# A new order for the opening of a long-convolution and feed-forward kernel, and for two steps of its repetitions

**Profiler page.** One profiled execution on the slowest core, in us unless ns is written; L12 is line 12 of the kernel. 1 busy time (PEld: TensorE's weight loads), 2 busy tenths in 40 slices (PEclk: granted clock), 3 DMA queues, 4 the chain that ended last, 5 costly groups with the idle time before them and its releaser, 6 DMA issues.

```text
span 194.7 us, 4149 instructions
## 1 busy us (share of the span) xinstructions
PE 184.9 (95%) x1452; PEld 179.5 (92%) x1452; DVE 156.7 (80%) x392; ACT 102.8 (53%) x239; POOL 109.2 (56%) x119
## 2 busy tenths in 40 slices
PE   7999995999999999999999999999999989999990
PEld 7787995999999999999999999999999989998990
DVE  2669799949998689959997799959996899547853
ACT  3668725682527913694537823693547725741800
POOL 1495999793746736663836645663836345941111
PEclk9999999999999999999999999999999999999998
DMA  6993020000300050000500050000200030010101
GB/s 183 349 408 101 3 108 2 3 2 3 108 0 0 2 151 16 3 0 6 156 3 0 7 161 0 0 3 10 97 3 2 3 108 0 0 57 2 54 3 54
DMA packets 7130, 10.57 MB, mean 54 GB/s; under 512 B 707, under 2 KB 5062, under 8 KB 6854
## 3 DMA queue, kind: packets, MB, share of 16 engines
q1 hardware_dynamic: 7110, 10.31, 16.1%
HBM read 8.21 MB, written 2.10 MB: 53 GB/s over the span
## 4 chain that ended last, share of the span: by engine, by line
PE 79%; DVE 9%; issue 5%; ACT 3%; POOL 2%; POOLq 0%; DVEq 0%; ACTq 0%
PE bank L300 13%; PE bank L439 8%; PE bank L443 8%; PE bank L440 8%; PE bank L380 7%; PE bank L304 7%; PE bank L488 6%; PE bank L489 6%; PE bank L497 6%; PE bank L326 3%; PE bank L431 2%; PE bank L310 2%; DVE acc L749 2%; PE bank L398 1%; POOL rstd L1022 1%
## 5 line engine op out<-in xcount | busy, mean ns | idle before, releaser
L632 ACT ACTIVATE h_f<-bank,cols 128x256 f32<-128x256 f32 x64 | 30.8, 487 | 33.5 <-PE bank L443 33.4
L1015 POOL TENSOR_TENSOR h_lo<-h_f,h_hi 128x512 fp32r<-128x512 f32 x28 | 37.0, 1328 | 11.3 <-ACT h_hi L634 10.5
L1022 POOL TENSOR_TENSOR rstd<-var_eps,mhalf 128x2 f32<-128x2 f32 x15 | 11.0, 734 | 44.4 <-DVE var_eps L831 44.4
L439 PE MATMUL bank<-x1T_hi,w_hi 128*128 128x256 f32 x128 | 33.5, 287 | 0.5 <-ACT x1T_hi L622 0.5
L440 PE MATMUL bank<-x1T_hi,w_lo 128*128 128x256 f32 x128 | 32.8, 281 | 0.0
L488 PE MATMUL bank<-w_hi,h_hi 128*128 128x256 f32 x128 | 32.6, 292 | 0.0
L489 PE MATMUL bank<-w_lo,h_hi 128*128 128x256 f32 x128 | 31.6, 282 | 0.0
L634 ACT ACTIVATE h_hi<-bank,cols 128x256 fp32r<-128x256 f32 x56 | 27.6, 493 | 0.0
L749 DVE SCALAR_TENSOR_TENSOR acc<-bank,cols,acc 128x255 f32<-128x255 f32 (+1 forms) x64 | 26.5, 472 | 0.1
L439 PEld LDWEIGHTS bank<-x1T_hi,w_hi 128*128 128x128 f32 x128 | 24.1, 188 | 0.9 <-ACT x1T_hi L622 0.9
L488 PEld LDWEIGHTS bank<-w_hi,h_hi 128*128 128x128 f32 x128 | 24.1, 188 | 0.4 <-DVE h_hi L898 0.2
(11 more groups left out here) (113 smaller groups left out, 460.8 us busy)
## 6 DMA issues: line engine op xcount, KB each, us to landing
x_f<-u_in SPq DMA_DIRECT2D x8, 256.0 KB, 2.9
w_f<-w_in SPq DMA_DIRECT2D x2, 1024.0 KB, 7.2
u_f<-uT_in SPq DMA_DIRECT2D x7, 256.0 KB, 3.0
out<-r SPq DMA_DIRECT2D x7, 256.0 KB, 3.2
wqkv_f<-wqkvT_in SPq DMA_DIRECT2D x3, 256.0 KB, 2.9
tables<-tables_in SPq DMA_DIRECT2D x1, 320.0 KB, 4.3
ssm<-ssmT_in SPq DMA_DIRECT2D x1, 256.0 KB
h_f<-uT_in SPq DMA_DIRECT2D x1, 256.0 KB, 4.6
```

The source lines that it names most:

```text
L439: pe.matmul(hid(s, g)[:, j, :], w1_hi[:, fs[k]], x1T_hi[:, k, :], start=k == 0, stop=False)
L632: last = act.activation(h_f[:, g, j, :], hid(s, g)[:, j, :], ACT.Gelu_apprx_tanh, bias=bias)
L1015: pool.tensor_tensor(h_lo[:, 2 * g:2 * g + 2, :], h_f[:, g, :, :], h_hi[:, 2 * g:2 * g + 2, :], ALU.subtract).then_inc(h_lo_done, 1)
```

**Old kernel.**

| | before |
|---|---|
| time, median of 3 runs | 197.07 us (196.98 to 198.67) |
| the profiled execution's own time | 196.69 us |
| its span in the trace | 194.7 us |
| TensorE busy | 184.9 us (95%) |
| VectorE busy | 156.7 us (80%) |
| ScalarE busy | 102.8 us (53%) |
| GpSimd busy | 109.2 us (56%) |
| TensorE in the chain that ended last | 79% |

**Computes.**

```python
q, k, v = (u @ W.T + b for each of q, k, v), transposed to (channel, time)
q, k = dwconv3(q), dwconv3(k)                    # causal, 3 taps
kv = k * v
y = irfft(rfft(kv, 512) * rfft(ssm_kernel, 512))[..., :256]
y = (y + kv * D_skip) * q
x1 = layernorm(u + y.T @ Wo.T + bo)
gate = sigmoid(x1 @ router_weight + router_bias)  # all rows are selected
out = layernorm(x1 + gate * (gelu(x1 @ w1 + b1) @ w2 + b2))   # 256 -> 1024 -> 256
```

**Modification.** The first two loads are cut in two and spread over two issuing queues, and the first key projection runs half by half as they land. Sequence 1 is projected in split form (u and the weights split first). On VectorE the first residual comes before the second query convolution. On GpSimd and ScalarE the lists of weight splits are reordered. In the repetitions the inverse transform comes after the whole up-projection, beside the kv transposes, and on VectorE the key convolution and kv precede the sums that make z. The diff, cut to its core:

```diff
...
         ld_u1 = sem("ld_u1")
+        ld_u0 = [sem(f"ld_u0_{n}") for n in range(KD)]
+        ld_wk = [sem(f"ld_wk{n}") for n in range(KD)]
         edge_step, edges_set = sem("edge_step"), sem("edges_set")
...
         def _(sp):
-            sp.dma_start(u_f[:, :, :], uT[0]).then_inc(ld_u, 16)
-            sp.dma_start(wqkv_f[:, 0, :], wqkvT[:, 0, :]).then_inc(ld_wqkv[0], 16)
+            for k in range(KD):
+                sp.dma_start(u_f[:, k, :], uT[0][:, k, :]).then_inc(ld_u0[k], 16)
             sp.dma_start(cols[:, :], cols_in).then_inc(ld_cols, 16)
-            sp.dma_start(wqkv_f[:, 1, :], wqkvT[:, 1, :]).then_inc(ld_wqkv[1], 16)
+            sp.dma_start(skip[:, :], drow).then_inc(ld_ssm, 16)
             sp.dma_start(tables[:, :], tables_in).then_inc(ld_tab, 16)
-            sp.dma_start(skip[:, :], drow).then_inc(ld_ssm, 16)
-            sp.dma_start(ssm[:, :, :], ssmT).then_inc(ld_ssm, 16)
+            sp.dma_start(u1_f, uT[1]).then_inc(ld_u1, 16)
             sp.dma_start(wqkv_f[:, 2, :], wqkvT[:, 2, :]).then_inc(ld_wqkv[2], 16)
-            sp.dma_start(u1_f, uT[1]).then_inc(ld_u1, 16)
             for done, one in started:
...
             def load_u(s):
-                sp.wait_ge(u_hi_done, s)
-                sp.wait_ge(u_lo_done, s)
-                if s == FILL:
+                if s == 2:
                     sp.wait_ge(qkv_ready, 3)
+                else:
+                    sp.wait_ge(u_hi_done, s)
+                    sp.wait_ge(u_lo_done, s)
                 sp.dma_start(u_f[:, :, :], uT[s]).then_inc(ld_u, 16)
...
-            def project32(s, m, e):
-
-                src = (u_f[:, :, :], u1_f)[s]
-                if e == 0:
-                    pe.wait_ge((ld_u, ld_u1)[s], 16)
-                    pe.wait_ge(ld_wqkv[m], 16)
-                    if m == 1:
-                        after(pe, kvT_hi_done, s)
-                    else:
-                        after(pe, conv_step[m // 2], 4 * s)
+            def project32_k():
+
                 for k in range(KD):
-                    last = pe.matmul(projected(s, m, e), wqkv_f[:, m, k * D + e * P:k * D + (e + 1) * P],
-                                     src[:, k, :], start=k == 0, stop=k == KD - 1)
-                if e == 1:
-                    last.then_inc(qkv_ready, 1)
-                elif s == 0 and m < 2:
-                    last.then_inc(half_ready, 1)
-
-            def project(s, which=range(3)):
+                    pe.wait_ge(ld_u0[k], 16)
+                    pe.wait_ge(ld_wk[k], 16)
+                    for e in range(KD):
+                        last = pe.matmul(projected(0, 0, e), wqkv_f[:, 0, k * D + e * P:k * D + (e + 1) * P],
+                                         u_f[:, k, :], start=k == 0, stop=k == KD - 1)
+                        if k == KD - 1:
+                            last.then_inc((half_ready, qkv_ready)[e], 1)
+
+            def project32(m):
+
+                pe.wait_ge(ld_wqkv[m], 16)
+                for e in range(KD):
+                    for k in range(KD):
+                        last = pe.matmul(projected(0, m, e), wqkv_f[:, m, k * D + e * P:k * D + (e + 1) * P],
+                                         u_f[:, k, :], start=k == 0, stop=k == KD - 1)
+                    if e == 0 and m < 2:
+                        last.then_inc(half_ready, 1)
+                last.then_inc(qkv_ready, 1)
+
+            def project(s, which=range(3), parts=range(KD)):
...
                     pe.wait_ge(u_hi_done, s + 1)
-                    if s == FILL:
+                    if s == 1:
                         pe.wait_ge(wqkv_hi_done, m + 1)
...
                             pe.wait_ge(gelu_done, NG * (s - FILL))
-                    for e in range(KD):
+                    for e in parts:
                         es = [slice(k * D + e * P, k * D + (e + 1) * P) for k in range(KD)]
...
                                         for k in range(KD)], late=(u_lo_done, s + 1) if e == 0 else None)
-                    last.then_inc(qkv_ready, 1)
+                    if e == KD - 1:
+                        last.then_inc(qkv_ready, 1)
...
-                pe.wait_ge(w2_hi_done, NG)
-                pe.wait_ge(w2_lo_done, NG)
-                pe.wait_ge(b2_set, 1)
-                pe.wait_ge(sel_set, 1)
                 pe.wait_ge(r2_ready, 2 * s + t + 1)
...
                         pe.wait_ge(gelu_done, NG * s + f // 2 + 1)
+                        if s == t == 0:
+                            pe.wait_ge(w2_hi_done, f // 2 + 1)
+                            pe.wait_ge(w2_lo_done, f // 2 + 1)
                     fs = slice(f * D, (f + 1) * D)
...
+                if s == t == 0:
+                    pe.wait_ge(b2_set, 1)
+                    pe.wait_ge(sel_set, 1)
                 pe.matmul(FFN[t][:, 0, :], sel[:, :], b2_hi[:, :], start=False, stop=True).then_inc(ffn_ready, 1)
...
                     ffn_up_first(i, mid, front)
+                    ffn_up(i, mid, front, pairs=range(2, NG))
                     inverse(i + 1)
-                    ffn_up(i, mid, front, pairs=range(2, NG))
                     transpose_kv(i + 2)
...
             pe.wait_ge(warm_set, 1)
-            keep_warm(bank[2], 8)
-            for e in range(KD):
-                project32(0, 0, e)
-            for e in range(KD):
-                project32(0, 1, e)
+            keep_warm(bank[2], 6)
+            project32_k()
+            project32(1)
             filters(0)
...
             forward32(0)
-            for e in range(KD):
-                project32(0, 2, e)
-            for m in range(2):
-                for e in range(KD):
-                    project32(1, m, e)
+            project32(2)
+            project(1, which=(0, 1))
+            project(1, which=(2,), parts=(0,))
             inverse(0)
-            project32(1, 2, 0)
-            project32(1, 2, 1)
+            project(1, which=(2,), parts=(1,))
             attention_out32(0)
...
             def split_u(s):
-                act.wait_ge(ld_u, 16 * s)
-                if s > FILL:
+                if s == 1:
+                    act.wait_ge(ld_u1, 16)
+                else:
+                    act.wait_ge(ld_u, 16 * (s - 1))
                     act.wait_ge(qkv_ready, 3 * s)
-                act.activation(u_hi[:, :, :], u_f[:, :, :], ACT.Copy).then_inc(u_hi_done, 1)
+                act.activation(u_hi[:, :, :], u1_f if s == 1 else u_f[:, :, :], ACT.Copy).then_inc(u_hi_done, 1)
...
+            for k in range(KD):
+                act.dma_start(wqkv_f[:, 0, k * D:(k + 1) * D], wqkvT[:, 0, k * D:(k + 1) * D]).then_inc(ld_wk[k], 16)
+            act.dma_start(wqkv_f[:, 1, :], wqkvT[:, 1, :]).then_inc(ld_wqkv[1], 16)
+            act.dma_start(ssm[:, :, :], ssmT).then_inc(ld_ssm, 16)
             act.wait_ge(zeroed, 3)
...
             first_tap(0, 0)
-            split_wqkv(0)
+            act.wait_ge(ld_wk[0], 16)
+            split_weight(ld_wk[1], wqkv_hi[:, 0, :], wqkv_f[:, 0, :], wqkv_hi_done)
+            split_u(1)
             split_wqkv(1)
-            split_wqkv(2)
-            split_weight(ld_tab, tab_hi[:, :], tables[:, 0:2 * P], tab_hi_done)
             act.wait_ge(filt_ready, 1)
...
             keep_kvT(0)
+            split_wqkv(2)
             for n in range(2):
...
                 act.activation(H[:, 1, 1, n, :], H[:, 1, 0, 1 - n, :], ACT.Copy).then_inc(filt_set, 1)
+            first_tap(0, 1)
             split_w1(0)
-            first_tap(0, 1)
+            first_tap(1, 0)
             split_w1(1)
-            first_tap(1, 0)
-            split_u(2)
             split_w1(2)
...
             split_weight(ld_wo, wo_hi[:, :], wo_f[:, :], wo_hi_done)
-            split_w2(0)
-            split_w2(1)
-            split_w2(2)
+            split_weight(ld_tab, tab_hi[:, :], tables[:, 0:2 * P], tab_hi_done)
+            split_u(2)
             first_tap(1, 1)
...
             act.activation(sel[:, :], sel_f[:, :], ACT.Copy).then_inc(sel_set, 1)
+            split_w2(0)
+            keep_kvT(1)
+            split_w2(1)
+            split_w2(2)
             split_w2(3)
-            keep_kvT(1)
             norm1(0)
...
                     split_x1T(i)
+                if front:
+                    shifted(i + 2, 0)
+                    make_kv(i + 2)
                 if mid:
...
                     moments2(i - 1)
-                if front:
-                    shifted(i + 2, 0)
-                    make_kv(i + 2)
                 route(i)
...
             make_kv(1)
+            residual1(0)
             shifted(1, 1)
-            residual1(0)
+            filter_products(1, 0)
+            split_x1T(0)
+            filter_products(1, 1)
             set_b2()
-            filter_products(1, 0)
-            filter_products(1, 1)
-            split_x1T(0)
             schedule(dve, body, start=1)
...
                 pool.wait_ge(u_hi_done, s + 1)
-                if s > FILL:
+                if s > 1:
                     pool.wait_ge(qkv_ready, 3 * s)
```

(21 more changed lines are left out.)

**Outcome.** New time over old: 1.0557, so slower.

| | before | after |
|---|---|---|
| time, median of 5 runs | 197.07 us | 208.21 us (207.85 to 209.69) |
| ratio to before, 95% interval | | 1.0557 (1.0501 to 1.0614) |
| the profiled execution's own time | 196.69 us | 208.68 us |
| its span in the trace | 194.7 us | 206.6 us |
| TensorE busy | 184.9 us (95%) | 188.4 us (91%) |

A forecast was written before the change was run, and what follows sets the result against it. The prediction took TensorE, busy for 95% of the span, to bound the kernel. It summed 197.07 + 5.5 (wait for h remainders) - 0.6 to 202.0 us, range 199.7 to 204.5.

The forecast's parts named there:

- the list on GpSimd swallows the early gain: Opening: 7.2 us queued behind z, then four h pieces, 5.3; last ends near 49.4 us, against 43.9; some 5.5 us added.
- z would end near 36.9 us: VectorE, opening: second z, before at 35.24 us, moves by about 2.6 later for key convolution and kv, about 1 returned.
- an earlier start: VectorE, opening: the chain to the second z starts sooner, returning about 1 us of the 2.6 added.
- the shorter projections: TensorE, opening: twelve one-pass matmuls for four fp32 ones save some 0.3 us per projection, 0.9 in all.
- the delay would pass through at its own length: TensorE, first down-projection: standing still for the last h piece adds some 5.5 us to the total.
- the new order of the repetitions needs no term in the sum: Repetitions: TensorE had no idle time to win; later second moments may hold h's remainders back a little, no size given.
- the tail would return half a microsecond: End of the kernel: the tail may return half a microsecond; 0.6 was subtracted in the sum.
- x1 would come 2 to 3 us sooner: Opening: first residual ahead of the query convolution brings x1 some 2 to 3 us earlier.
- TensorE enter the feed-forward 2.5 us sooner: Opening: TensorE expected in its first feed-forward about 2.5 us sooner, having lost 1.96 us waiting for the first normalized x1.
- the wanted gain: Opening: the 2.5 us gained stay if h remainders never hold TensorE, 194.5 us; chance of faster by over 1% 0.08.

**Why the prediction had the direction right and the size wrong.**

The main cause: in repetition 0 TensorE stands still for the remainders of h, which GpSimd makes last in a fixed list. The change put four more weight remainders between GpSimd's wait for the second z and these pieces, and it made z itself later. The last piece ended at 52.55 us instead of 43.90. With nothing but those four remainders moved in the old kernel the time rose from 197.1 to 202.3 us; with only the wait moved behind all the remainders in the new one it fell from 208.2 to 203.4.

- That the list on GpSimd swallows the early gain, and TensorE stands still: right. From z to the last piece I forecast 12.5 us; it took 12.76, and 8.66 before. That it came so close is in part luck: the remainders and the bias sum took 7.8 us and not 7.2, the pieces of h 4.9 and not 5.3.
- That z would end near 36.9 us: this step failed. I added 2.6 us for the key convolution ahead of z, which is right, and took off 1 us for an earlier start that did not come. The first residual began at 25.91 us, 0.3 later than before, so the query convolution now behind it (1.8 us) was a plain addition to z: 0.3, 1.8 and 2.6 make 4.7 us, and z was 4.55 later. One reason is a wait that I did not see: half of the query projection of sequence 1, moved ahead of the first inverse transform, waited 1.71 us for VectorE. With that move undone z ended 1.09 us earlier and the kernel took 206.8 us. Even so the inverse began no sooner than in the old kernel, counted from the query projection of sequence 0 (5.66 us, 5.67 before), as it waits there for the first z: what the shorter projections saved became a wait. z ended at 39.79, 2.9 us behind the forecast, and with 0.3 more from the list and 0.2 from a lower clock TensorE's delay at the end of the first down-projection was 8.9 us and not 5.5.
- That the delay would pass through at its own length: it did not. While TensorE waited, the granted clock fell to 0.50, and the matmuls behind the wait took 1.9 us longer than before. With matmuls of zeros in the wait the kernel took 205.6 us instead of 208.2. I had no term for this.
- That the new order of the repetitions needs no term in the sum: this failed, as repetitions 1 to 5 took 1.8 us more. The second moments, now behind the key convolution on VectorE, let GpSimd begin the h remainders later (in its list the roots that need these moments come first), and TensorE waited for the last of them, 1.15 us once and about 0.26 three times. I named this as a possible small cost and left it out of the sum. With the old order of the repetitions put back these waits were gone and the kernel took 204.9 us.
- That the tail would return half a microsecond: it returned 0.7, in repetition 6, which no longer waited for its x1. I had named no reason, so the size is luck.
- That x1 would come 2 to 3 us sooner, and TensorE enter the feed-forward 2.5 us sooner: this failed; TensorE reached the transposition of x1 0.66 us sooner.

So the terms are 8.9 where I had 5.5, 1.9 for the clock and 1.8 for the repetitions where I had nothing, and a return of 0.7 where I had 0.6: 11.9 us in the profiled span, 11.1 in the median times. The gains and losses of the single runs overlap (each that shortens the wait also shortens the time at the low clock), so they don't add up to the whole exactly. Not tried: an opening that keeps the split-form projections with the old place of the four remainders; how much of the wanted gain is there stays open.

**What to carry to other kernels.**

In a pipeline of fixed lists, a move is priced by what then stands behind the next wait, on each engine: list all that is queued between that wait and the piece the bottleneck needs, and add it up. Work that an engine could do while it waits should stand ahead of the wait, unless it slows what is waited for. A gain is counted only when the event that starts the new chain is shown to come earlier; here it came later.

**What the runs showed of the hardware.**

- The wait cost TensorE more than its length: in the changed kernel, with 4.15 us of idle time and three times 0.43 behind it, the granted clock was 0.50 for some 10 us (47.3 to 57.5), 1.9 us of extra time behind the wait. In the old kernel with only the four remainders moved on GpSimd no wait for h remainders was above 1.2 us, and the clock still fell to 0.50 (from 46 to 52 us): there the four waits were 0.80, 1.17, 0.73 and 0.43 us. In the changed kernel with the wait for z moved behind the remainders the waits were 1.63, 1.08 and 0.72 us and the clock stayed at 1.00 in the profiled execution; what sets these two apart is not shown.
- VectorE's sums of two SBUF tiles took 1.55 and 1.21 us beside a busy GpSimd, 0.68 and 0.69 without; its operations with a PSUM operand kept their time. Small operations with one input were held up too: the copy for b2 took 1.27 us beside a busy GpSimd and 0.28 without, the one on the mean 1.34 and 0.17.
- GpSimd's side of it: wo's remainder took 1.72 us in the changed kernel, while VectorE subtracted two SBUF tiles beside it, and 1.28 us before.
